# Attention and feed-forward on eight cores: where the second half's row-maximum tiles stand in the order of work

## The edit

The steps `M:1.0.0` to `M:1.1.9` move up, from between the score tiles to between `M:0.1.2` and `S:0.0.0`. As the last `M` step now stands ahead of every score tile, all score tiles rotate over four banks (the rule `n > last_m` is unchanged). The wait of `NS` on max_read is restated by position in the order.

```diff
--- before.py
+++ after.py
@@ -26,18 +26,18 @@
 
 
 ORDER = """
-    LN WU:0 W:0 W:1 T LT QK:0 AB:0 W:2 EL:0 CV:0 TH:0 WU:5 AA:0 QK:1 W:3 SQ:0 W:4 WU:2 AB:1 M:0.0.0 M:0.0.1 M:0.0.2
-    TH:1 CV:1 EL:1 MS:0 W:5 M:0.0.3 AA:1 M:0.0.4 RR:0 M:0.0.5 GG:0 CV:2 V M:0.0.6 SQ:1 TL:0 M:0.0.7 LW:0 WU:3 MS:1
-    M:0.0.8 WU:4 M:0.0.9 WU:1 RR:1 TRIG LW:1 TL:1 PP:0 LW:2 M:0.1.0 SC:0.1 CS:0.1 M:0.1.1 PP:1 LK GG:1 HI:0.1 M:0.1.2
-    SC:0.2 FG:0 LO:0.1 CS:0.2 FG:1 M:0.1.3 HH:0 SC:1.2 NS:0.0 HH:1 M:0.1.4 FG:2 HI:0.2 FG:3 LO:0.2 HH:2 M:0.1.5
-    M:0.1.6 HH:3 ST:0.0 FG:4 M:0.1.7 SC:1.1 M:0.1.8 FG:5 EXPS M:0.1.9 CS:1.2 S:0.0.0 M:1.0.0 NS:0.1 S:0.0.1 M:1.0.1
-    S:0.0.2 M:1.0.2 S:0.0.3 ST:0.1 M:1.0.3 S:0.0.4 PV:0.0 M:1.0.4 CS:1.1 S:0.0.5 M:1.0.5 S:0.0.6 M:1.0.6 S:0.0.7
-    M:1.0.7 S:0.0.8 M:1.0.8 HH:4 S:0.0.9 M:1.0.9 S:0.1.0 M:1.1.0 HI:1.2 PV:0.1 HH:5 M:1.1.1 HI:1.1 M:1.1.2 S:0.1.1
-    NS:1.0 LO:1.1 S:0.1.2 PV:0.2 OC:0 S:0.1.3 M:1.1.3 S:0.1.4 M:1.1.4 LO:1.2 OT:0 S:0.1.5 PV:1.0 S:0.1.6 M:1.1.5
-    ST:1.0 S:0.1.7 M:1.1.6 M:1.1.7 S:0.1.8 S:0.1.9 PV:1.1 PV:1.2 M:1.1.8 DN:0 M:1.1.9 S:1.0.0 OC:1 NS:1.1 DN:1 S:1.0.1
-    S:1.0.2 S:1.0.3 ST:1.1 S:1.0.4 S:1.0.5 Y:0 S:1.0.6 S:1.0.7 OT:1 S:1.0.8 DN:2 PV:2.0 S:1.0.9 S:1.1.0 PV:2.1 PV:2.2
-    DN:3 S:1.1.1 S:1.1.2 OC:2 AT:0.0 Y:1 S:1.1.3 S:1.1.4 S:1.1.5 S:1.1.6 S:1.1.7 S:1.1.8 PV:3.0 S:1.1.9 AT:0.1 OT:2
-    PV:3.1 PV:3.2 OP:0.0 OC:3.0 OT:3.0 OC:3.1 OP:0.1 OT:3.1 AT:1.0 AT:1.1 OP:1.0 OP:1.1"""
+    LN WU:0 W:0 W:1 T LT QK:0 AB:0 W:2 EL:0 CV:0 TH:0 WU:5 AA:0 QK:1 W:3 SQ:0 W:4 WU:2 AB:1 M:0.0.0 M:0.0.1 M:0.0.2 TH:1
+    CV:1 EL:1 MS:0 W:5 M:0.0.3 AA:1 M:0.0.4 RR:0 M:0.0.5 GG:0 CV:2 V M:0.0.6 SQ:1 TL:0 M:0.0.7 LW:0 WU:3 MS:1 M:0.0.8
+    WU:4 M:0.0.9 WU:1 RR:1 TRIG LW:1 TL:1 PP:0 LW:2 M:0.1.0 SC:0.1 CS:0.1 M:0.1.1 PP:1 LK GG:1 HI:0.1 M:0.1.2 M:1.0.0
+    M:1.0.1 SC:0.2 M:1.0.2 FG:0 M:1.0.3 M:1.0.4 LO:0.1 CS:0.2 FG:1 M:1.0.5 M:1.0.6 M:0.1.3 HH:0 M:1.0.7 SC:1.2 NS:0.0
+    HH:1 M:1.0.8 M:0.1.4 FG:2 M:1.0.9 M:1.1.0 HI:0.2 FG:3 M:1.1.1 LO:0.2 HH:2 M:1.1.2 M:0.1.5 M:0.1.6 HH:3 M:1.1.3
+    ST:0.0 FG:4 M:1.1.4 M:1.1.5 M:0.1.7 M:1.1.6 SC:1.1 M:0.1.8 FG:5 M:1.1.7 M:1.1.8 EXPS M:0.1.9 M:1.1.9 CS:1.2 S:0.0.0
+    NS:0.1 S:0.0.1 S:0.0.2 S:0.0.3 ST:0.1 S:0.0.4 PV:0.0 CS:1.1 S:0.0.5 S:0.0.6 S:0.0.7 S:0.0.8 HH:4 S:0.0.9 S:0.1.0
+    HI:1.2 PV:0.1 HH:5 HI:1.1 S:0.1.1 NS:1.0 LO:1.1 S:0.1.2 PV:0.2 OC:0 S:0.1.3 S:0.1.4 LO:1.2 OT:0 S:0.1.5 PV:1.0
+    S:0.1.6 ST:1.0 S:0.1.7 S:0.1.8 S:0.1.9 PV:1.1 PV:1.2 DN:0 S:1.0.0 OC:1 NS:1.1 DN:1 S:1.0.1 S:1.0.2 S:1.0.3 ST:1.1
+    S:1.0.4 S:1.0.5 Y:0 S:1.0.6 S:1.0.7 OT:1 S:1.0.8 DN:2 PV:2.0 S:1.0.9 S:1.1.0 PV:2.1 PV:2.2 DN:3 S:1.1.1 S:1.1.2 OC:2
+    AT:0.0 Y:1 S:1.1.3 S:1.1.4 S:1.1.5 S:1.1.6 S:1.1.7 S:1.1.8 PV:3.0 S:1.1.9 AT:0.1 OT:2 PV:3.1 PV:3.2 OP:0.0 OC:3.0
+    OT:3.0 OC:3.1 OP:0.1 OT:3.1 AT:1.0 AT:1.1 OP:1.0 OP:1.1"""
 
 
 TAKES = {
@@ -635,7 +635,7 @@
                             ins.then_inc(max_read, 1)
                 elif k == "NS":
                     _, j, q = s
-                    dve.wait_ge(max_read, FILLS * (2 * j + q + 1))
+                    dve.wait_ge(max_read, 1 + max(n for u, n in m_at.items() if u[1:3] == (j, q)))
                     dve.tensor_scalar(neg_shift[:, j, q], row_max[:, j, q], -1.0 / SHIFT, None, ALU.mult).then_inc(neg_ready, 1)
                 elif k == "ST":
                     _, j, q = s
```

## The computation

```python
xn = layernorm(x)                                  # per core 512 x 256
q, k, v = split(xn @ Wq), split(xn @ Wk), split(xn @ Wv)   # 16 heads of 16
q_amp, k_amp = amp_norm(q), amp_norm(k)            # softplus, then divided by its rms
q_phi, k_phi = pi * tanh(split(xn @ Wqp)), pi * tanh(split(xn @ Wkp))
scores_dot = q . k / sqrt(16)
scores_phase = (q_amp cos q_phi . k_amp cos k_phi + q_amp sin q_phi . k_amp sin k_phi) / sqrt(16)
scores = scores_dot + 0.5 * tanh(lambda_raw) * scores_phase
attn = softmax(causal(scores))
out = x + (attn @ v) @ Wo + (silu(xn @ w_gate.T) * (xn @ w_up.T)) @ w_down.T   # hidden 768
```

## Baseline

| what | before |
|---|---|
| median of 3 runs | 165.11 us (165.0 to 166.8) |
| span of the profiled execution, slowest core | 163.0 us |
| spans of the eight cores | 153.4 to 163.0 us |
| PE busy | 143.2 us (88%) |
| DVE busy | 73.5 us (45%) |
| ACT busy | 66.4 us (41%) |
| POOL busy | 43.7 us (27%) |
| chain that ended last | PE 74%, DVE 9%, DMA 7%, issue 5% |

### One profiled run, no edit

One profiled execution on the slowest core, in us unless ns is written; L12 is line 12 of the kernel. 1 busy time (PEld: TensorE's weight loads), 2 busy tenths in 40 slices (PEclk: granted clock), 3 DMA queues, 4 the chain that ended last, 5 costly groups with the idle time before them and its releaser, 6 DMA issues.

```text
span 163.0 us, 2001 instructions; the slowest of 8 cores (153.4 to 163.0 us)
## 1 busy us (share of the span) xinstructions
PE 143.2 (88%) x681; PEld 57.2 (35%) x681; DVE 73.5 (45%) x207; ACT 66.4 (41%) x103; POOL 43.7 (27%) x41
## 2 busy tenths in 40 slices
PE   6869529899943999799999999999999999999971
PEld 4524203454411344222233213233554445333450
DVE  2771957769984499643322432233123100200272
ACT  3344981824990366622124534112135302742220
POOL 7150899531055099900003380000000000000000
PEclk9977955579998799955555555555799569965699
DMA  4699450822003919100000599000000000000003
GB/s 120 191 305 351 152 75 0 136 30 64 0 4 72 92 22 133 15 0 1 0 0 2 91 123 109 2 0 1 0 4 1 0 0 0 4 0 0 0 0 129
DMA packets 6059, 9.10 MB, mean 56 GB/s; under 512 B 768, under 2 KB 4128, under 8 KB 6048
## 3 DMA queue, kind: packets, MB, share of 16 engines
q1 hardware_dynamic: 6048, 8.95, 27.3%
HBM read 4.46 MB, written 0.52 MB: 31 GB/s over the span
## 4 chain that ended last, share of the span: by engine, by line
PE 74%; DVE 9%; DMA 7%; issue 5%; ACT 1%; SPq 0%; DVEq 0%
PE ps_s L888 10%; PE ps_o L902 10%; PE ps_m L858 9%; PE ps_s L887 8%; PE ps_w L763 8%; PE ps_s L889 6%; PE ps_w L751 4%; PE ps_w L800 3%; PE ps_w L821 3%; DMA stacks<-t_hi 3%; PE ps_m L888 3%; DMA x_in<-in_x 2%; DMA stacks<-shift 2%; DVE unread L631 2%; PE ps_w L755 2%
## 5 line engine op out<-in xcount | busy, mean ns | idle before, releaser
L631 DVE CUSTOM_DVE_ANT_0 unread<-ps_m,mask_m 128x512 bf16<-128x512 f32 (+3 forms) x64 | 28.7, 486 | 38.7 <-PE ps_m L858 38.7
L507 ACT ACTIVATE probs<-ps_s 128x512 f32<-128x512 f32 x30 | 17.9, 598 | 47.3 <-PE ps_s L889 47.2
L858 PE MATMUL ps_m<-stacks 16*128 16x512 f16 (+3 forms) x64 | 18.9, 389 | 10.4 <-issue 4.9
L887 PE MATMUL ps_s<-stacks 97*128 97x512 f16 (+3 forms) x48 | 19.9, 415 | 1.1 <-DMA stacks<-shift 1.1
L888 PE MATMUL ps_s<-stacks 48*128 48x512 f16 (+3 forms) x48 | 19.4, 403 | 0.0
L902 PE MATMUL ps_o<-probs,v_sb 128*17 128x512 f32 (+3 forms) x128 | 16.6, 654 | 0.0
L889 PE MATMUL ps_s<-mask_t,big_ident 128*128 128x128 f16 x48 | 13.2, 274 | 0.0
L858 PEld LDWEIGHTS ps_m<-stacks 16*128 16x128 f16 x64 | 4.7, 102 | 22.6 <-issue 15.8
L667 DVE TENSOR_TENSOR feat_w<-ps_w,feat_w 128x256 f16<-128x256 f32 x4 | 1.7, 423 | 21.5 <-ACT feat_w L522 21.5
L299 POOL TENSOR_TENSOR h_lo<-feat_w,h_hi 128x512 f16<-128x512 f32 x4 | 4.6, 1157 | 24.0 <-ACT h_hi L495 24.0
L751 PE MATMUL ps_w<-x_hi,w_f 128*128 128x512 f16 x32 | 9.3, 416 | 1.4 <-DVE x_lo L578 1.4
(11 more groups left out here) (129 smaller groups left out, 222.6 us busy)
## 6 DMA issues: line engine op xcount, KB each, us to landing
stacks<-part_lo SPq DMA_DIRECT2D x12, 128.0 KB, 4.7
stacks<-cs_hi SPq DMA_DIRECT2D x4, 256.0 KB, 4.4
probs<-in_w_gate SPq DMA_DIRECT2D x1, 768.0 KB, 9.8
probs<-in_w_up SPq DMA_DIRECT2D x1, 768.0 KB, 10.8
probs<-in_w_down SPq DMA_DIRECT2D x1, 768.0 KB, 12.0
x_in<-in_x SPq DMA_DIRECT2D x2, 256.0 KB, 3.6
stacks<-t_hi SPq DMA_DIRECT2D x2, 256.0 KB, 4.4
stacks<-cs_hi SPq DMA_DIRECT2D x4, 128.0 KB, 5.4
```

The costliest lines, as they stand in the source:

```text
L507: act.activation(probs[:, q, f * 512:(f + 1) * 512], s_bank(s), ACT.Exp, scale=SCORE).then_inc(exp_done, 1)
L631: ins = dve.tensor_tensor_reduce(unread[:, n % 2, col:col + width], ps_m[:, n % 2, col:col + width], mask_m[:, S - width:S], 1.0, LEAST, A ...
L858: ins = pe.matmul(ps_m[:, n % 2, col:col + width], stacks[0:HD, j, head, Q, qt * P:(qt + 1) * P], stacks[0:HD, j, head, KH, 0:width], star ...
L887: pe.matmul(o, stacks[0:2 * R + 1, w, head, KH, keys], stacks[0:2 * R + 1, w, head, Q, queries], start=True, stop=False)
```

## Forecast, written ahead of the run

TensorE was taken to bound the kernel once scores start, VectorE to be tighter among the gates; 165.1 + 9.0 - 9.9 = 164.2, less about 3 us by the clock, gave 161 us, range 152 to 170.

## Measured

Slower: a run takes 4.7% more time than it did.

The changed kernel takes 171.37 us (170.88 to 172.57) against 165.06 us: 1.047 times the time, 95% interval 1.029 to 1.065. It is slower by 6.3 us, outside the range of 152 to 170 us and on the other side of the forecast.

A forecast was written before the change was run, and what follows sets the result against it.

The forecast's parts named there:

- 9 us more: At the end of the gates: the first score tile was to come about 9 us later.
- the tighter engine among the gates: Among the gates: VectorE was taken as tighter than TensorE; the twenty moved tiles are about 13.1 us of VectorE.
- 4.6 us of idle time: Among the gates: VectorE sat idle for 1.67 and 2.74 us, 4.6 us with a third short gap, which tiles could fill.
- gates split by waits: Among the gates: TensorE waits for each maximum two tiles on, which splits gates; 0.5 us was added.
- the way to the other side: Gates broken up by waits on VectorE lose full clock, up to 7 us, while scores stay at half speed: 171 us.
- The chance given to slower: For the whole kernel: a chance of 0.27 that the change makes it slower by over 1%.
- worth 9.9 us on the chain of the scores: In the first score stretch: taking out the twenty second-half maximum tiles saves about 9.9 us of chain.
- some 3 us more by the clock: In the score stretch: full clock may come earlier without these tiles; fully some 15 us, likeliest about 3 us.
- the matmuls of 16 rows keep the scores at half clock: In the score stretch: 16-row maximum matmuls between score matmuls go with half clock; without them full clock may come earlier.
- the four banks: In the score stretch: rotating score tiles over four banks gives little while TensorE is saturated.

## Afterwards

### Why the prediction was wrong

The main cause: the move more than doubled the stretch of the gates, from 16.3 to 36.0 us on the mean of the eight cores, where the forecast allowed 9 us more; the scores gave back 11.3 us, about what was forecast. In the longer gates TensorE spent 6.7 us on the moved tiles' own matmuls, 5.9 us in waits for VectorE, and 7.5 us more on the same matmuls at a lower clock; against these 20.1 us about a microsecond of other idle time went. Runs with the pieces taken out split the 19.7 us so:

- With the twenty tiles left out the stretch took 16.8 us, and the kernel 151.5 us. So nothing else lengthened it.
- With their matmuls on TensorE but no reduction on VectorE and no wait for one, it took 25.1 us, 8.3 us more. In it TensorE was busy 6.7 us longer and waited 2.6 us for the first half's own tiles, while a wait of 1.1 us that had stood at the end of the stretch was gone. The tiles' own time on TensorE, 6.7 us, was the first part that the forecast left out. It took the stretch for VectorE's and charged VectorE time alone, though TensorE had been busy there for 15.0 of 16.1 us and had no room for twenty tiles at 0.32 us (full clock) to 0.54 us (half clock).
- With the reductions it took 36.0 us. Of these last 10.9 us, 3.3 are added waits of TensorE (2.6 to 5.9 us) and 7.5 are TensorE taking 29.9 us for the same matmuls that took 22.4 us, as the granted clock of the stretch fell from 0.83 to 0.69. The 48 matmuls of the gates alone took 17.9 us from start to start where they had taken 13.5. With full-height matmuls filled into the pauses the waits went to 0.1 us, the clock to 0.85 and these 48 matmuls to 13.2 us. As both runs give the clock back, one with the 16-row matmuls and no added ones, it is the pauses that cost it; the run without reductions also takes VectorE's work away, but VectorE cannot be what bounds the stretch, as it idled for 12.3 of the 37.8 us.

Point by point:

- The forecast took VectorE for the tighter engine among the gates and charged the tiles there with its work alone, 13.1 us less 4.6 us of idle time: this step failed. VectorE was busy in 25.5 of the 37.8 us of the slowest core, TensorE in 31.6 us, and the rest of TensorE's time was waits. Cutting 6.2 us of VectorE's work, by reducing fewer columns, shortened the stretch by 3.3 us only, and left 4.9 us of waits.
- It added 0.5 us for gates split by waits: mis-sized. The waits were 5.9 us. A tile takes TensorE 0.3 us and VectorE 0.7 us, and there are two banks, so in a cluster of tiles TensorE waits from the third one on; during a gate VectorE drains what is filled and then idles, 11.2 us in all on the slowest core for the end of a gate. Neither engine could use the other's slack in this order.
- It named, as the way to the other side, that the gates lose full clock while the scores stay at half speed, 171 us. That came about, at 171.4 us, though the near match of the two figures is luck: the named sum had up to 7 us for the clock and nothing for the tiles' matmuls. The clock cost about 7.5 us, and the tiles' matmuls and the waits another 12.6. The chance given to slower, 0.27, was too small.
- It held the tiles to be worth 9.9 us on the chain of the scores, and some 3 us more by the clock: near, 11.3 us in all. The reasoning behind the 3 us failed. The forecast held that the matmuls of 16 rows keep the scores at half clock. With no such tile left in the whole second half the scores still ran at 0.50 for some 30 us. On the slowest cores full clock came back 49 us behind the first score tile before and 39 us behind it after; these 10 us are the time of the tiles taken out and no more. Full-height matmuls added behind each score tile of the first half did raise the clock (0.56 to 0.75 over the first 45 us), so it does depend on what stands between the score matmuls, but the 16-row tiles are not needed to hold it down.
- It gave the four banks little: right. With the first half's scores back on two banks the kernel took 172.0 us against 171.4.

What the Trainium skill says in "TensorE: Matmul & The Clock Gate", section "A second HAM failure mode: psum-queue depth-cycling", fits the waits and the clock: a kernel that cycles through accumulation banks pauses TensorE between groups of matmuls often enough that its clock swings between half and full, and pays in throughput. This case's trace agrees: 11 waits of 6.0 us in all, the longest 1.8 us, and a clock of 0.64 in the slowest core's gates. By the same page, section "LDWEIGHTS (loading the stationary operand)", the time of a weight load goes by its columns, and few rows make it no cheaper. The trace agrees here too: on the slowest core with the change loads of 16x128 took 103 ns in the mean and loads of 97x128 106 to 111 ns. What a tile of 16 rows costs a full TensorE is the 0.3 us above.

Still open is why the clock falls soon behind the first score tile, and why it returns at the same place of the work, just ahead of the first down product (by 117 us before, 49 us behind the first score tile; by 128 us after, 39 us behind it). Open too is which of the waits take the clock down: the core with the longest waits, 6.5 us, had the highest clock in its gates. Nor was it tried whether the tiles would pay among the gates with a third bank, or one at a time between halves of a gate.

### What to carry to other kernels

Before work is moved to an engine with slack, charge it on both engines that it touches: here VectorE had idle time, but each tile also took 0.3 to 0.5 us of a TensorE that was 93% busy. Where two engines alternate over two buffers, slack counts only if it lies between the tiles: a cluster whose consumer takes twice the producer's time stalls the producer from its third tile on. And on TensorE such pauses here cost more than their own length, 3.3 us of added waits came with 7.5 us of slower matmuls.

### What was not expected of the hardware

The scores have two ways to run. In nearly every core they fall to half clock at or soon after their start, but 3 of the 64 core traces stayed at full clock for their first 30 us, on the same instructions as the other cores of their run: one with the pauses filled, one without the second half's tiles, one with the tiles on TensorE alone. In the kernel without the second half's tiles core 4 spanned 134.8 us and the others 141.7 to 149.7 us. Cores 4 and 2 of that execution, from the gates on:

```profile
core 4: us, PE busy (x) PEld busy (x) DVE busy (x) ACT busy (x) POOL busy (x), PEclk, DMA share, GB/s
51.00:68.00 17.00, 15.54 (x67) 5.94 (x67) 12.75 (x37) 8.91 (x13) 12.11 (x8) 0.90 0.62 79
68.00:98.00 30.00, 29.09 (x208) 12.27 (x208) 4.21 (x8) 16.52 (x28) 7.30 (x5) 1.00 0.39 45
```

```profile
51.00:68.00 17.00, 16.13 (x64) 6.08 (x65) 11.09 (x31) 8.00 (x13) 10.84 (x7) 0.80 0.61 79
68.00:98.00 30.00, 29.29 (x125) 8.17 (x124) 4.62 (x11) 13.23 (x21) 8.99 (x6) 0.56 0.38 45
```

In the same 30 us core 4 recorded 208 matmuls and core 2 recorded 125, at clocks of 1.00 and 0.56. Since the kernel's time is that of its slowest core, a gain of this kind counts only if all eight get it. What sets a core on one way or the other is not shown.
